# Second products of a mixture-of-experts layer issued per expert pair, with one 1024-column weighting

### What is the reference?

```python
x = x + conv_attention(_ln_c(x))            # attention along each image row of 32
t = _to_tokens(x)
xf = _ln_t(t).reshape(-1, 64)
probs = softmax(xf @ gate_w + gate_b)       # 8 experts
top2_vals, top2_idx = top_k(probs, 2)
cw = zeros((N, 8)).at[arange(N)[:, None], top2_idx].add(top2_vals)
acc = 0
for e in range(8):                          # every expert is computed for every token
    h = gelu(xf @ W1[e] + b1[e], approximate=False)   # 64 -> 128
    y = h @ W2[e] + b2[e]                             # 128 -> 64
    acc = acc + cw[:, e, None] * y
out = t + acc
```

### Which lines change?

The second products of a pair, for both chunks of 512 tokens, are issued together at the end of the odd slot behind the pair's lag, instead of one chunk at the end of every slot. They fill both banks of `ps_y`. VectorE then makes one weighting of 1024 columns for each pair, at the end of the same odd slot, and GpSimd adds it in two additions of 512 columns. The buffer `gy` becomes two tiles of 1024 columns.

```diff
--- before.py
+++ after.py
@@ -39,7 +39,7 @@
 
 
 KEEP_START, KEEP_SHORT, KEEP_QK, KEEP_SOFTMAX = 16, 3, 7, 8
-ADDS = SLOTS - CHUNKS
+ADDS = CHUNKS * (EPAIRS - 1)
 X_LOADS = ((0, 1), (1, 2), (2, 4), (4, IMAGES))
 HALF_TILES = TILES // CHUNKS
 
@@ -69,7 +69,7 @@
 
 def second_product(slot, base, offset):
 
-    return Img(base, offset - (slot < LAG)), (slot - LAG) % SLOTS
+    return Img(base, offset - (slot < LAG)), (slot - LAG) % SLOTS // 2
 
 
 def iterations(eng, body):
@@ -162,12 +162,12 @@
         cw_t = sb("cw_t", [EXPERTS * TILES, P])
         cw_all = [sb(f"cw_all{n}", [P, EPAIRS, TOKENS]) for n in range(2)]
         h = sb("h", [HIDDEN, SLOTS, TOKENS])
-        gy = sb("gy", [P, 2, CHUNK])
+        gy = [sb(f"gy{n}", [P, TOKENS]) for n in range(2)]
         acc = [sb(f"acc{n}", [P, TOKENS]) for n in range(2)]
 
 
         ps_h = pb("ps_h", [P, 2, TOKENS])
-        ps_y = pb("ps_y", [P, 2, CHUNK])
+        ps_y = pb("ps_y", [P, TOKENS])
         za = pb("za", [P, CHUNK])
         zb = pb("zb", [P, CHUNK])
         scores = za[:, 0:TILES * WIDTH].rearrange("p (t k) -> p t k", k=WIDTH)
@@ -249,7 +249,7 @@
                     wait(sp, cwt_ready, c.m + 1)
                     sp.dma_start(cw_dram[c.m, :, :].rearrange("e (t q) -> (e t) q", q=P), cw_t[:, :])\
                       .then_inc(cw_stored[c.par], 16)
-                    wait(sp, y_weighted, SLOTS * (c.m - 1))
+                    wait(sp, y_weighted, EPAIRS * (c.m - 1))
                     wait(sp, cw_stored[c.par], 16 * (c.half + 1))
                     for pair in range(EPAIRS):
                         for half in range(2):
@@ -330,13 +330,14 @@
                         pool.tensor_tensor(probs[:, :, :], sc_exp[:, :, :],
                                            sc_inv[:, :].unsqueeze(2).to_broadcast([P, TILES, WIDTH]),
                                            ALU.mult).then_inc(probs_ready, 1)
-                    c, event = second_product(slot, base, off)
-                    if c.exists() and event >= CHUNKS:
-                        at = slice((event % CHUNKS) * CHUNK, (event % CHUNKS + 1) * CHUNK)
-                        wait(pool, y_weighted, SLOTS * c.m + event + 1)
-                        wait(pool, gy_added, ADDS * c.m + max(event - 3, 0))
-                        pool.tensor_tensor(acc[c.par][:, at], acc[c.par][:, at], gy[:, event % 2, :], ALU.add)\
-                            .then_inc(gy_added, 1)
+                    c, pair = second_product(slot, base, off)
+                    if slot % 2 == 1 and c.exists() and pair > 0:
+                        wait(pool, y_weighted, EPAIRS * c.m + pair + 1)
+                        for chunk in range(CHUNKS):
+                            at = slice(chunk * CHUNK, (chunk + 1) * CHUNK)
+                            wait(pool, gy_added, ADDS * c.m + CHUNKS * (pair - 2) + chunk + 1 if pair > 1 else 0)
+                            pool.tensor_tensor(acc[c.par][:, at], acc[c.par][:, at], gy[pair % 2][:, at], ALU.add)\
+                                .then_inc(gy_added, 1)
             iterations(pool, body)
 
         @block.scalar
@@ -616,24 +617,20 @@
                         run(score_sum, a)
                         run(score_inverse, a)
                         run(gate_weights, b)
-                    c, event = second_product(slot, base, off)
-                    if c.exists():
-                        pair, chunk = event // CHUNKS, event % CHUNKS
-                        at = slice(chunk * CHUNK, (chunk + 1) * CHUNK)
-                        wait(dve, mm2_done, SLOTS * c.m + event + 1)
-                        if chunk == 0:
-                            wait(dve, cw_loaded[c.par][pair], 32 * (c.half + 1))
-                        if event == 0:
+                    c, pair = second_product(slot, base, off)
+                    if slot % 2 == 1 and c.exists():
+                        wait(dve, mm2_done, EPAIRS * c.m + pair + 1)
+                        wait(dve, cw_loaded[c.par][pair], 32 * (c.half + 1))
+                        if pair == 0:
                             wait(dve, y_done, CHUNKS * (c.m - 1))
                             if c.fixed and c.m == 0:
                                 dve.wait_ge(w_loaded, 16 * W_DMAS)
-                        if pair == 0:
-                            dst = acc[c.par][:, at]
+                            dst = acc[c.par]
                         else:
-                            wait(dve, gy_added, ADDS * c.m + event - 3)
-                            dst = gy[:, event % 2, :]
-                        nc.vector.scalar_tensor_tensor(dst, ps_y[:, event % 2, :], b2_col[:, pair:pair + 1],
-                                                       cw_all[c.par][:, pair, at], ALU.add, ALU.mult)\
+                            wait(dve, gy_added, ADDS * c.m + CHUNKS * max(pair - 2, 0))
+                            dst = gy[pair % 2]
+                        nc.vector.scalar_tensor_tensor(dst[:, :], ps_y[:, :], b2_col[:, pair:pair + 1],
+                                                       cw_all[c.par][:, pair, :], ALU.add, ALU.mult)\
                           .then_inc(y_weighted, 1)
             iterations(dve, body)
 
@@ -770,16 +767,16 @@
                         y_transpose(1)
 
 
-                    c2, event = second_product(slot, base, off)
-                    if c2.exists():
-                        pair, chunk = event // CHUNKS, event % CHUNKS
-                        at = slice(chunk * CHUNK, (chunk + 1) * CHUNK)
+                    c2, pair = second_product(slot, base, off)
+                    if slot % 2 == 1 and c2.exists():
                         if not c.exists():
                             wait(pe, h_ready, SLOTS * c2.m + 2 * pair + 2)
-                        wait(pe, y_weighted, SLOTS * c2.m + event - 1)
-                        for half in range(2):
-                            last = mm(ps_y[half * CH:(half + 1) * CH, event % 2, :], w2_sb[:, pair + EPAIRS * half, :],
-                                      h[:, 2 * pair + half, at])
+                        wait(pe, y_weighted, EPAIRS * c2.m + pair)
+                        for chunk in range(CHUNKS):
+                            at = slice(chunk * CHUNK, (chunk + 1) * CHUNK)
+                            for half in range(2):
+                                last = mm(ps_y[half * CH:(half + 1) * CH, at], w2_sb[:, pair + EPAIRS * half, :],
+                                          h[:, 2 * pair + half, at])
                         last.then_inc(mm2_done, 1)
             iterations(pe, body)
```

### Where does the old version spend its time?

The page is one execution under the profiler, slowest core; times in us unless marked ns, Lnnn a source line. Parts: engine busy times, 40 slices in busy tenths (PEclk is TensorE's granted clock), DMA queues, the critical chain, the costliest instruction groups (busy, mean ns, idle before and its releaser), DMA issues.

```text
span 426.4 us, 9324 instructions
## 1 busy us (share of the span) xinstructions
PE 404.1 (95%) x3008; PEld 173.2 (41%) x3008; DVE 315.1 (74%) x752; ACT 268.5 (63%) x336; POOL 256.5 (60%) x232
## 2 busy tenths in 40 slices
PE   5687789999999999999999999999999999999994
PEld 5566543433443443434443433434344343423221
DVE  2256949697888879797888889797888767665454
ACT  1344468676675857676676858677676847474740
POOL 7645554856758584856657584856657544552525
PEclk9989999999999999999999999999999999999997
DMA  5990080626154361817154361817063452718362
GB/s 119 171 188 0 6 197 7 157 66 161 41 124 105 77 148 28 197 25 169 31 136 89 88 137 28 197 25 178 22 145 79 103 125 53 173 42 183 85 143 49
DMA packets 40102, 43.63 MB, mean 102 GB/s; under 512 B 26768, under 2 KB 31888, under 8 KB 40080
## 3 DMA queue, kind: packets, MB, share of 16 engines
q1 hardware_dynamic: 38896, 43.06, 45.0%
q10 hardware_dynamic: 1184, 0.30, 0.3%
HBM read 38.62 MB, written 4.72 MB: 102 GB/s over the span
## 4 chain that ended last, share of the span: by engine, by line
PE 85%; issue 4%; DVE 4%; POOL 4%; ACT 2%; DMA 1%; POOLq 0%; DVEq 0%
PE ps_h L645 30%; PE ps_y L645 27%; PE za L645 10%; PE zb L645 8%; PE za L660 2%; PE zb L675 2%; PE zb L693 2%; PE zb L660 2%; POOL rstd L302 1%; DMA resid<-in_x 1%; POOL acc L338 1%; PE za L685 1%; POOL xn L322 1%; POOL xc L295 1%; ACT k_t L387 1%
## 5 line engine op out<-in xcount | busy, mean ns | idle before, releaser
L372 ACT ACTIVATE h<-ps_h,b_col 128x1024 f32<-128x1024 f32 x128 | 142.6, 1116 | 84.7 <-PE ps_h L645 84.0
L338 POOL TENSOR_TENSOR acc<-acc,gy 128x512 f32<-128x512 f32 x96 | 122.1, 1274 | 115.9 <-DVE gy L635 115.9
L645 PE MATMUL ps_h<-x2t,w_sb 64*128 64x512 f32 x512 | 144.2, 641 | 0.0
L645 PE MATMUL ps_y<-h,w_sb 128*64 128x512 f32 x512 | 137.0, 614 | 0.4 <-DVE gy L635 0.3
L635 DVE SCALAR_TENSOR_TENSOR gy<-ps_y,b_col,cw_all 128x512 f32<-128x512 f32 x96 | 71.6, 746 | 25.4 <-PE ps_y L645 23.5
L645 PEld LDWEIGHTS ps_h<-x2t,w_sb 64*128 64x128 f32 x512 | 38.6, 184 | 54.1 <-issue 49.8
L302 POOL TENSOR_TENSOR rstd<-var,minus_half 128x8 f32<-128x8 f32 x32 | 52.6, 1643 | 9.8 <-DVE var L432 9.5
L645 PEld LDWEIGHTS ps_y<-h,w_sb 128*64 128x64 f32 x512 | 26.2, 135 | 59.3 <-DVE acc L635 22.0
L295 POOL TENSOR_TENSOR xc<-resid,mean 128x512 f32<-128x512 f32 x32 | 33.4, 1044 | 20.5 <-DVE mean L422 16.9
L635 DVE SCALAR_TENSOR_TENSOR acc<-ps_y,b_col,cw_all 128x512 f32<-128x512 f32 x32 | 23.9, 748 | 23.0 <-PE ps_y L645 22.7
L351 ACT ACTIVATE sq<-xc 128x512 f32<-128x512 f32 x32 | 20.1, 628 | 21.0 <-POOL xc L295 20.9
(11 more groups left out here) (74 smaller groups left out, 470.0 us busy)
## 6 DMA issues: line engine op xcount, KB each, us to landing
cw_all<-cw_rows SPq DMA_DIRECT2D x128, 256.0 KB, 5.6
out<-resid SPq DMA_DIRECT2D x15, 256.0 KB, 2.6
w_sb<-in_L_ffn_W SPq DMA_DIRECT2D x3, 256.0 KB, 5.2
resid<-in_x SPq DMA_DIRECT2D x1, 512.0 KB, 4.8
cw_rows<-cw_t SPq DMA_DIRECT2D x16, 32.0 KB, 1.9
resid<-in_x SPq DMA_DIRECT2D x1, 256.0 KB, 4.2
resid<-in_x ACTq DMA_DIRECT2D x1, 256.0 KB, 4.6
out<-resid SPq DMA_DIRECT2D x2, 128.0 KB, 2.0
```

The costliest lines, as they stand in the source:

```text
L338: pool.tensor_tensor(acc[c.par][:, at], acc[c.par][:, at], gy[:, event % 2, :], ALU.add)\
L372: nc.scalar.activation(h[:, slot, :], ps_h[:, slot % 2, :], ACT.Gelu, bias=b1_col[:, e:e + 1])\
L645: return nc.tensor.matmul(*args, start=True, stop=True)
```

### How fast was the old version?

| | before |
|---|---|
| median of 3 runs | 430.52 us (428.23 to 431.05) |
| profiled execution | 428.17 us, span 426.4 us |
| TensorE matmul busy | 404.1 us, 95% |
| VectorE busy | 315.1 us, 74% |
| ScalarE busy | 268.5 us, 63% |
| GpSimd busy | 256.5 us, 60% |
| mean granted TensorE clock | 0.99 of full speed |
| TensorE's share of the chain that ended last | 85% |

### What happened to the run time?

Change in run time: +12.5%.

| | before | after |
|---|---|---|
| median of four runs | 429.38 us (428.21 to 431.05) | 482.68 us (479.67 to 483.19) |
| span of the profiled execution | 426.4 us | 481.4 us |
| TensorE matmul busy | 404.1 us, 95% | 413.4 us, 86% |
| VectorE / GpSimd busy | 315.1 / 256.5 us | 300.9 / 254.9 us |
| mean granted TensorE clock | 0.99 | 0.937 |

The ratio is 1.1255, 95% interval 1.1208 to 1.1302: the changed kernel is slower by 12.6%, and the time lies far above the forecast range.

What follows compares the result with a forecast made beforehand. TensorE, gapless at 23.86 us per image, was taken as the bound; a recurring stall of 15 x 1.6 = 24 us plus about 2 us at the end gave 430.5 + 26 = 456 us, range 438 to 464.

Steps and rivals of the forecast that it cites:

- the direction: Whole kernel: slower by over 1%, chance 0.85; within 1%, 0.10; faster by over 1%, 0.05.
- The delay of the chain: Slot 3: weighting 0.55 us longer, two GpSimd additions, 1.2 us more; sums of squares 1.7 us late, recurring each image.
- The consumer: TensorE would meet the delayed chain at the transposes of probs_t, ended at 216.48 us and taken at 217.05 before the change.
- 0.6 us of slack: At the transposes of probs_t: margin before the change, subtracted from the delay per image.
- 1.0 us of earlier arrival: TensorE reaches the transposes of probs_t 1.0 us earlier, since slot 0's second product now comes behind them.
- VectorE's part: On the way to probs_t: 0.3 us net of weighting saved, and 0.3 us guessed from 0.8 us of stalls and gaps.
- The gain of pairing: TensorE's second products: adjoining two groups of four gives back some 0.03 us, about 2 us in all at best.
- the term of the stall: TensorE's wait at probs_t: 1.5 us or a little more per image, recurring, 15 x 1.6 = 24 us.

### Why the prediction had the direction and the start of the chain, and half of the size

**Main cause.** The changed kernel is 12.6% slower because GpSimd makes two additions, behind a weighting that ends 0.5 us later, ahead of the centering of the second layer norm. That delays, through squares and routing on VectorE, the score shift (the attention scores less their maximum), which TensorE waits for ahead of its output transposes, 3.4 us in each image, and TensorE's clock halves behind the wait. With nothing else changed than the place of these two additions, behind the centering instead of ahead of it, the kernel took 428.98 us, 1.0036 times the kernel before as measured beside it (1.0007 to 1.0064), against 482.68 us.

**The delay of the chain: right.** The prediction said that the weighting of slot 3 would last 0.55 us longer, that a second addition would follow, 1.2 us more, and that the sums of squares of the second layer norm would come about 1.7 us late. They come 4.79 us after the gate products instead of 3.03, 1.76 us late. It also said that VectorE's queue would carry this on and that the delay would recur in each image. It does: 49.2 us of the 55.0 us in the span come in eleven images.

**The consumer: wrong.** The prediction followed the chain to its end, the transposes of the attention weights (`probs_t`), and compared only these with TensorE, with 0.6 us of slack. TensorE meets the chain earlier, at the score shift: the output transposes of slot 7 overwrite the bank `za` that holds the scores, so they wait for `soft_shifted`. That wait is in the code of both kernels, and before the change it was met by a hair. Timelines of VectorE and of TensorE of the kernel before:

```profile
209.58 0.42 DVE L443 TENSOR_TENSOR sc_sh<-za,sc_max 128x256 f32<-128x256 f32 x1
```

```profile
210.42 0.66 PE L660 MATMUL za<-ident,acc 128*128 128x128 f32 x4
```

The shift ended at 210.00 us, and TensorE began the transposes at 210.42, 0.42 us later. Counted from the gate products of the same image (201.94 before, 223.30 after), the shift ended at 8.06 us before and at 233.82 - 223.30 = 10.52 us after, 2.46 us later. TensorE was ready at 8.48 us before and, with the first products done at about 230.42, at 7.12 us after, 1.36 us earlier: one group of four second products less stands ahead of it (1.01 us), and groups that now adjoin save the rest. The sum is 2.46 + 1.36 - 0.42 = 3.40 us; in the ten images of the steady part the trace shows gaps of 3.42 to 3.48 us.

Term by term, the prediction had 1.7 us late, 1.0 us of earlier arrival and 0.6 us of slack, not far from the 1.76, 1.36 and 0.42 us measured at the nearer consumer. What it had with the wrong sign is VectorE's part: it took 0.6 us off for fewer weightings and less idle time on the way. Up to the score shift VectorE lost another 0.70 us instead (2.46 less 1.76). Before the change only the second half of the weighting of pair 0 stood between the sums of squares and the shift (0.74 us); after it the whole does (1.28 us). At `probs_t`, where the prediction expected the stall, TensorE now comes at 243.26 us to data that were ready at 241.78.

**The clock: left out.** The prediction took all of TensorE's work at full clock. After each of these gaps the granted clock fell: in one image 0.56 over the 6.9 us behind the gap, 1.00 over the following 12.7 us, with TensorE busy throughout. Eight second products took 3.68 us instead of 1.89. Twelve products that nobody reads, put into the gap, held the mean clock at 0.986 instead of 0.937, left the end of the score shift where it was (10.51 us after the gate products, 10.52 without them), and brought the kernel from 482.68 to 460.68 us; an image took 26.34 us instead of 28.39. So the clock costs 22 us of the 53. The slow products are carried around the same loop, since the next weighting in slot 3, and with it the next score shift, comes as much later. The Trainium skill, TensorE: Matmul & The Clock Gate, under "HAM oscillation — how this bites in real kernels", tells of a kernel whose TensorE is set back to the lower clock by waits for DMA in every turn of its loop. By that rule this case is one of the same kind, and the trace agrees: a slow stretch behind every gap of 3.4 us, none behind the gaps of 0.7 to 0.9 us that were left when the additions were moved.

**The gain of pairing: right in sign, too small.** The prediction gave pairing 0.03 us per pair, read from sixteen second products in 3.96 us in the emptying of the pipeline, taken as one series back to back. They are two series of eight, of 1.94 us each, with a break of 0.09 us between them (415.67 to 415.76 us) in which the third group waited for its bank, so the mean of four groups hid what adjoining saves. In the steady part a group of four second products takes 1.01 us up to the start of the next work, and eight take 1.87 us: the second four cost 0.86 us, 0.15 us less. The first products of slots 6 and 7, now neighbours, take some 1.92 us for eight (1.99 us less the 0.07 us by which ends overlap the next start) where two groups took 1.06 us each, another 0.20 us. Products of the other stages that now adjoin each other save some 0.2 us more. With the additions moved, an image took 23.73 us (from 225.00 to 248.73), of which 0.86 us lie between the first products and the transposes, so that TensorE's own work is about 22.9 us, 1.0 us less than before. The Trainium skill, TensorEngine Tiling (Array Packing), under "Key Properties", says that changing the tiling mode drains TensorE. The trace agrees with a cost of that kind, 0.15 us for each group of second products saved; no run here separates the drain from other costs of starting a group.

**The sum, closed.** 22.9 us of work and a gap of 3.4 to 3.5 us give 26.3 to 26.4 us; the run with the gap filled shows 26.34 us. The trace of the changed kernel shows 28.39 us, so the slow clock takes 2.05 us. An estimate from the clock itself agrees: over the 6.93 us behind the gap the mean is 0.75 in seven of the ten images and 0.56 in three, which loses 1.7 and 3.0 us of full speed, 2.1 us in the mean. Against 23.86 us the whole is 4.53 us per image, where the prediction had 1.6 us. The step that failed is the term of the stall: 3.4 us and not some 1.5 us, because the nearer consumer, the score shift, was passed over, and with it VectorE's loss up to it; and the clock, 22 us of the 53, had no term. That the run without the clock's fall came to 460.68 us, near the forecast of 456, is partly luck: the stall was set too low, and so was the gain of pairing.

**What was not the cause.** With the second products put back into every slot and all else as changed, the kernel took 482.6 us, though by other waits (3.46 us in an image, at a mean clock of 0.98); and with the additions moved the burst stayed and the time was 428.98 us. So the burst on TensorE is not the cause by itself. With the 1024-column weighting cut into two of 512 it took 474.04 us: starting the first addition earlier gives back 9 us, not 53 us. The removal of one fixed cost per weighting is real (VectorE's busy time fell from 315.1 to 300.9 us) and bought no time: with the additions moved it was still there, and the kernel took as long as before.

**What stays open.** A gap of 0.7 to 0.9 us remains with the additions moved, and takes back nearly all of what pairing gives. The trace of that run points to its origin. Timeline of VectorE:

```profile
229.82 1.28 DVE L637 SCALAR_TENSOR_TENSOR acc<-ps_y,b_col,cw_all 128x1024 f32<-128x1024 f32 x1 [0.80 <-PE ps_y L647]
...
232.41 0.42 DVE L449 TENSOR_TENSOR sc_sh<-za,sc_max 128x256 f32<-128x256 f32 x1
```

VectorE stood 0.80 us for the paired products, which ended at 229.62. From there it needed 3.21 us to the end of the shift, 232.83, and the transposes began 0.15 us later; TensorE had only 2.50 us of work left ahead of them. The difference is the 0.86 us between its first products and the transposes. By this reading the gap belongs to the pairing itself, as the weighting can't start before both chunks are there; no run here tested it.

### What carries over to other kernels?

When work on a helper engine is bundled, look at what stands behind it in that engine's order: two additions in the place of one, at a late point, held up a centering that began a long chain. Follow a delayed chain to its first consumer on the bounding engine, and list every wait of that engine on it with its slack, those that guard a reused bank too. And look at a new gap on TensorE twice, for its length and for the granted clock behind it: here 3.4 us of gap cost another 2.05 us of slow clock. Work put into the gap must end when the awaited data come: 12 products gave back 22 us, and 20, which overshot, 2.5 us.

### What did the runs show of the hardware?

The clock fell also behind gaps shorter than the 3.4 us of most images. A gap of 3.06 us, with the weighting cut in two, was followed by eight second products in 3.68 us, and one of 2.33 us near the end of the changed kernel by eight in 3.54 us. The length of the gap alone doesn't tell whether the clock falls. With the weighting cut in two, a gap of 2.74 us in the first such image was followed by eight second products in 1.94 us, at full clock. With the second products put back into every slot, waits of 2.3 to 2.4 us stood in every image of the steady part, and the mean clock over the 6.9 us behind them was 1.00 in one image (from 231.75 us) and 0.75 in another (from 146.86 us). How much is lost behind like gaps varies too: behind 3.42 to 3.48 us the mean clock over 6.93 us was 0.75 or 0.56, and images of the changed kernel take 28.0 or 29.3 us. Timeline of TensorE of the changed kernel:

```profile
403.44 0.67 PE L657 MATMUL za<-ident,acc 128*128 128x128 f32 x4 [2.33 <-DVE sc_sh L444]
404.03 3.54 PE L642 MATMUL ps_y<-h,w_sb 128*64 128x512 f32 x8
```

A float32 product of 128 columns, with 128 rows and 128 columns of the array in use, took 0.23 us in the filled gap (40 instructions in 4.57 us for 20 products), while a float32 transpose of the same shape is one instruction and took 0.15 us.
